# Edge loops of a graph network whose length is read from memory

## The chip, the cores and the metric

The kernel runs on one core of a Trainium2 chip. The core has five engines that run their own instruction streams and meet through semaphores: PE (matrix products, with PEld for its weight loads), DVE (vector work), ACT (activations), POOL (general work, and here the scatters into memory) and SP (which only starts transfers and handles semaphores). The metric is the device time of one execution in microseconds (us). Three timed runs of the kernel before gave 2377.35, 2382.7 and 2387.39 us, so the median is 2382.7 us.

## The reference, cut to what matters

625 nodes have 768 features each, and 20000 edges run from a node `src` to a node `dst`. Two graph attention layers come first (8 heads, then 1 head), and behind them a mixture of experts on the 625 rows. One layer is

```python
fs = (x @ Ws + bs).reshape(-1, H, D)
fd = (x @ Wd + bd).reshape(-1, H, D)
e = leaky_relu(fs[src] + fd[dst], 0.2)
logits = einsum('ehd,hd->eh', e, attn)
m = segment_max(logits, dst)
ex = exp(logits - m[dst])
alpha = ex / segment_sum(ex, dst)[dst]
out = elu(segment_sum(alpha[:, :, None] * fs[src], dst))
```

and a layer normalization. `src` is drawn evenly from the nodes; `dst` is 625 times the square of an even draw, so that low nodes get more edges. The number of edges is fixed at 20000; how they fall on the nodes depends on the data.

## The kernel before, in words

The kernel runs one stage after the other, with a barrier of all engines between them: order and projection of layer 0, edge stage 0, attention 0, projection 1, edge stage 1, attention 1, routing, experts, and a last copy. The weights of the experts are loaded behind these barriers, so no transfer of a later stage starts early.

**Items and octets.** Nodes are cut into 5 tiles of 125 (`P`, `T`). An edge belongs to one of 25 groups, by its dst tile and its src tile (`group`, line 382). The order stage sorts the edges into items of 128 lanes (`EB`), and an item holds edges of one group only, so that a group of n edges takes n/128 items, rounded up. `until` (line 400) is the running sum of the groups' items; its last column is the number of items in use. Items behind that number are padding: their lanes scatter to spare rows behind the table. Eight items are an octet (`G`). `OCTETS` is the worst case, 23 octets: (20000 + 25 * 127) / 128 gives 181 items.

**The order stage.** 40 steps (`lanes`, line 441 on DVE; `to_item`, line 316 on POOL and line 361 on ACT; the products of line 339 on PE) sort the edges with one-hot products. Buffers let POOL run 4 steps ahead of PE (`BUFS`). After step 2 DVE runs `item_words` (lines 453 to 489), a chain of small operations, each of which waits for the one before (`link`, class `Chain`), and so delays its next step. It computes for every item the group, the tiles and `landed_by`, which says how many earlier scatters must have landed before this one may start. `order_dve` ends with the table of scatter rows. The projection follows, with the counting of edges, which runs over all 23 octets before and after the change.

**The edge stage (lines 687 to 864), once per layer.** For every pair j of items:

- PE `rows` (line 748) spreads the local node numbers over the partitions; PE needs no data from the loop for it but a free bank.
- ACT `picks` (line 794) makes the one-hot matrix `pick` of it in two activations.
- PE `sums` (line 764) gathers fs[src] + fd[dst] with 16 products into PSUM, two sets of banks in turn; the set of pair j is free when DVE has read that of pair j-2 (`z_used`).
- DVE, layer 0: `weigh` (line 818) reads PSUM, `head_sums` (line 828) reduces to 8 logits per lane. DVE runs them as weigh(j+1), head_sums(j). Layer 1: `dots` (line 841) does both in one operation per item.
- POOL copies the item's row numbers (`index`, line 719), waits for the logits and for `landed`, and starts the scatter (line 730). SP counts the scatters that landed (lines 707 to 713) into `landed`.

Octet 0 is written out on every engine, and a loop `Fori(1, OCTETS)` does the other 22, one octet a turn; on DVE in layer 0 the loop does 21 and the last octet is written out behind it. At the head of its turn PE loads two words with the tile numbers of the octet from SBUF (`node_tiles`, line 153) and unpacks them; the addresses of its products depend on them. The order of the work is the order written in the code. Behind the loop POOL waits for all scatters (line 743), the barrier follows, and attention loads the table (`pair`, line 895) and starts.

The experts' stage already has loops that end at a register: `final_tile` (line 1419) loads one word from SBUF on each engine, and `Fori(2, end + 1)` (lines 1525, 1610, 1669, 1751) loops to it.

Of the kernel before, what the change touches and what calls it, by code (L numbers as in the profile page):

```python
# [41 lines left out]
OCTETS = -(-((E_GNN + GROUPS * (EB - 1)) // EB) // G)  # L42
INFLIGHT = 5
# [80 lines left out]
def graph_layers(nc, a, gnn, sb, dram, psum, bank, x_rows, ident, eps, before, ones):  # L124
# [11 lines left out]
    landed_by = gb("landed_by", [1, NQI], I32)  # L136
    minus_node = gb("minus_node", [P, 1])
# [15 lines left out]
    def node_tiles(pe, g):  # L153

        words = [pe.value_load(tile_words[0:1, c, bass.ds(g, 1)], min_val=0, max_val=(T - 1) * (8 ** G - 1) // 7)
                 for c in range(2)]
        return [[((word >> (3 * u)) & 7).with_bounds(min_val=0, max_val=T - 1) for u in range(G)] for word in words]

# [6 lines left out]
    for k in range(2):  # L165
# [64 lines left out]
        with stage(nc) as (project, sem):  # L230
# [141 lines left out]
            def order_dve(dve):  # L372
# [80 lines left out]
                def item_words():  # L453
# [14 lines left out]
                    link(nc.vector.tensor_copy(landed_by[:], landed_f[:]))  # L468
                    link(nc.vector.tensor_scalar(item_group[:], item_group[:], float(GROUPS - 1), None, ALU.min))
# [217 lines left out]
        with stage(nc) as (edges, sem):  # L687
# [11 lines left out]
            with nc.Block() as block:  # L699
                @block.sync  # L700
                def _(sp):
                    for lo, hi in APART:
                        sp.dma_start(lin_row[lo:hi].rearrange("p h s -> p (h s)"),
                                     lin_tab[k].rearrange("h s -> (h s)").partition_broadcast(hi - lo)).then_inc(lin_in, 16)

                    sp.sem_inc(landed, 1)
                    for u in range(G):
                        sp.wait_ge(scattered[u], 16)
                        sp.sem_inc(landed, 1)
                    with sp.Fori(1, OCTETS) as g:  # L710
                        for u in range(G):
                            sp.wait_ge(scattered[u], (g + 1) * 16)
                            sp.sem_inc(landed, 1)
                    sp.wait_ge(lin_in, 32)

                @block.gpsimd
                def _(pool):
# [15 lines left out]

                    index(0, 0)
# [4 lines left out]
                    with pool.Fori(1, OCTETS) as g:  # L739
                        for u in range(G):  # L740
                            index((u + 2) % G, g * G + u + 2)
                            scatter(u, g * G + u)
                    pool.wait_ge(landed, OCTETS * G + 1)
# [3 lines left out]
                def _(pe):  # L747
# [34 lines left out]
                    rows(0, 1, 1, False)  # L782
                    tiles = node_tiles(pe, 0)
# [3 lines left out]
                    with pe.Fori(1, OCTETS) as g:  # L787
                        tiles = node_tiles(pe, g)
                        for i in range(4):
                            sums(i, g * 4 + i, tiles, True)  # L790
                            rows(g + i // 2, (i + 2) % 4, g * 4 + i + 2, True)

                @block.scalar
                def _(act):
# [9 lines left out]

                    for i in range(4):
                        picks(i, i, False)
                    with act.Fori(1, OCTETS) as g:
# [4 lines left out]
                def _(dve):  # L812
# [32 lines left out]

                    if H > 1:
                        weigh(0, 0, False)
                        for i in range(4):
                            weigh((i + 1) % 4, i + 1, i == 3)
                            head_sums(i, i, False)  # L850
                        with dve.Fori(1, OCTETS - 1) as g:
                            for i in range(4):
                                weigh((i + 1) % 4, g * 4 + i + 1, True)
                                head_sums(i, g * 4 + i, True)
                        for i in range(4):
                            if i < 3:
                                weigh(i + 1, (OCTETS - 1) * 4 + i + 1, True)
                            head_sums(i, (OCTETS - 1) * 4 + i, True)
                    else:
                        for i in range(4):  # L860
                            dots(i, i, False)
                        with dve.Fori(1, OCTETS) as g:
# [922 lines left out]
```

## Time and profile before

| | us |
|---|---|
| median of 3 runs | 2382.7 |
| lowest and highest run | 2377.35 and 2387.39 |
| profiled execution, its own time | 2378.36 |
| its span | 2376.7 |
| PE busy | 1898.7 (80%) |
| DVE busy | 1396.3 (59%) |
| POOL busy | 946.2 (40%) |
| ACT busy | 752.5 (32%) |

Stages on the span of 2376.7 us, read from the first and last instructions of each: order and projection of layer 0 from 0 to 286.4, edge stage 0 to 653.9, attention 0 and projection 1 to 891.2, edge stage 1 to 1259.2, attention 1, routing and the experts to the end. The busy share of an engine is an average over these stages, and says little about any of them: the stages follow each other without overlap, so each has its own limit. Register, branch and semaphore instructions are not counted as busy; they show under the names PEldq, ACTq, DVEq, POOLq and SPq.

### The profile page before, as it was taken

Reading aid. Unit: us, or ns where it says so; the run is one execution under the profiler, and the core shown is the slowest. Engines: PE = TensorE matmul, PEld = TensorE weight load, DVE = VectorE, ACT = ScalarE, POOL = GpSimd, SP = SyncE. Lnnn points to the kernel's source line nnn. Section 1 sums busy time; section 2 is a strip of 40 time slices with the busy share of each in tenths; the row PEclk is TensorE's granted clock in tenths of the full one; section 3 lists DMA queues with packets and bytes.
Section 4 is the critical chain, followed back from the end, with each engine's and each line's share of the span. In section 5 each row is a group of like instructions: output and inputs, shape, how many; then the busy total and the mean of one; then the engine's idle time right before and its main releaser. Section 6 shows DMA issues by size and latency. Waiting matters only on the chain. (4 is left out here: it accounts for less than half of the span.)

```text
span 2376.7 us, 37610 instructions
## 1 busy us (share of the span) xinstructions
PE 1898.7 (80%) x8604; PEld 1381.4 (58%) x8605; DVE 1396.3 (59%) x1798; ACT 752.5 (32%) x1149; POOL 946.2 (40%) x1193
## 2 busy tenths in 40 slices
PE   0469898888658599888875417999999999999895
PEld 0345577777547357777763315766676666666663
DVE  7977598889779334444443642354635555556552
ACT  1540133333245113333321202233423344235331
POOL 2770056666502005666661134443343343334331
PEclk9999899999878799999997757999999999999998
DMA  9300100000071300000002241137642678746754
GB/s 296 89 1 1 43 3 2 2 2 2 2 169 43 113 0 6 0 0 0 0 0 59 87 157 61 28 114 252 226 145 62 194 251 310 242 149 214 244 182 132
DMA packets 89462, 230.79 MB, mean 97 GB/s; under 512 B 32473, under 2 KB 32975, under 8 KB 88634
## 3 DMA queue, kind: packets, MB, share of 16 engines
q1 hardware_dynamic: 60728, 202.27, 25.6%
q0 software_dynamic: 23216, 23.98, 5.2%
q10 hardware_dynamic: 5472, 3.96, 0.7%
q8 instruction: 25, 0.41, 0.1%
q14 instruction: 21, 0.17, 0.0%
HBM read 199.41 MB, written 32.65 MB: 98 GB/s over the span
## 5 line engine op out<-in xcount | busy, mean ns | idle before, releaser
L730 POOL DMA_INDIRECT logit_tab<-logit,idx x368 | 357.0, 970 | 283.0 <-DVE relu L841 109.4
L1588 PE MATMUL psum<-w,hT 128*128 128x384 f32 x1344 | 454.2, 496 | 0.0
L1588 PEld LDWEIGHTS psum<-w,hT 128*128 128x128 f32 x1344 | 258.9, 194 | 172.1 <-issue 11.3
L774 PE MATMUL psum<-fs_hi,pick 125*128 x736 | 269.4, 366 | 69.5 <-ACT pick L802 67.2
L841 DVE SCALAR_TENSOR_TENSOR relu<-psum,attn_s 128x768 f32<-128x768 f32 x184 | 168.9, 955 | 182.1 <-PE psum L774 171.9
L1110 DVE TENSOR_TENSOR w_lo<-w_in_rows,w_hi 128x1536 fp32r<-128x1536 f32 x96 | 172.5, 1851 | 170.4 <-ACT w_hi L1107 170.4
L774 PE MATMUL psum<-fd_hi,pick 125*128 x736 | 267.1, 363 | 0.0
L797 ACT ACTIVATE away<-psum,minus_node 125x512 f32<-125x512 f32 x184 | 126.6, 688 | 431.2 <-PE psum L757 427.8
L774 PE MATMUL psum<-fd_lo,pick 125*128 x736 | 250.0, 340 | 0.0
L774 PE MATMUL psum<-fs_lo,pick 125*128 x736 | 249.6, 339 | 0.0
L1487 POOL PARTITION_BROADCAST all_rows<-row x112 | 196.6, 1755 | 83.6 <-DMA row<-in_L_ffn_ln_b 66.7
L774 PEld LDWEIGHTS psum<-fs_hi,pick 125*128 125x128 f32 x736 | 139.0, 189 | 109.2 <-issue 101.1
L818 DVE SCALAR_TENSOR_TENSOR relu<-psum,attn_s 128x1536 f32<-128x1536 f32 x92 | 161.3, 1753 | 45.4 <-PE psum L774 45.3
L1503 POOL DMA_INDIRECT total_rows<-y,out_idx x28 | 47.0, 1677 | 348.3 <-DVE y L1733 333.4
L628 PE MATMUL psum<-weights,xT 128*125 128x384 f32 x480 | 166.4, 505 | 12.5 <-DMA weights<-in_L_gnn_Wos 8.5
L1564 PE MATMUL psum<-w_hi,xgT_hi 128*128 128x512 f32 x504 | 154.9, 416 | 19.8 <-DVE xgT_lo L1689 16.1
L774 PEld LDWEIGHTS psum<-fd_hi,pick 125*128 125x128 f32 x736 | 139.1, 189 | 48.2 <-issue 7.9
L719 POOL COPY idx<-slot_row 128x1 int32 (+1 forms) x372 | 72.8, 196 | 233.3 <-POOLq L71 232.2
L1643 ACT COPY hT<-psum 128x512 f32<-128x512 f32 x84 | 43.8, 595 | 373.0 <-PE psum L1575 373.0
L828 DVE TENSOR_REDUCE logit<-relu 128x16 f32<-128x1536 f32 x92 | 160.3, 1743 | 0.0
L1107 ACT CAST w_hi<-w_in_rows 128x1536 fp32r<-128x1536 f32 x96 | 136.7, 1472 | 65.4 <-DMA w_in_rows<-in_L_ffn_fc_w 55.1
L1564 PE MATMUL psum<-w_lo,xgT_hi 128*128 128x512 f32 x504 | 146.9, 400 | 0.0
(299 smaller groups left out, 3059.4 us busy)
## 6 DMA issues: line engine op xcount, KB each, us to landing
w_in_rows<-in_L_ffn_fc_w SPq DMA_DIRECT2D x96, 768.0 KB, 6.5
w<-in_L_ffn_fc_w SPq DMA_DIRECT2D x96, 768.0 KB, 8.1
logit_tab<-absent SPq DMA_DIRECT2D x5, 2187.5 KB
pair<-logit_tab SPq DMA_DIRECT2D x5, 2187.5 KB
logit_tab<-logit,idx POOLq DMA_INDIRECT x368
weights<-in_L_gnn_W1s SPq DMA_DIRECT2D x1, 2304.0 KB
weights<-in_L_gnn_W1d SPq DMA_DIRECT2D x1, 2304.0 KB
weights<-in_L_gnn_Wos SPq DMA_DIRECT2D x1, 2304.0 KB
```

Of the source, the lines that this page charges most:

```text
L628: last = nc.tensor.matmul(half_bank(m)[0:P, 0:HALF], xT[:, kk, t * P:(t + 1) * P], weights[:, c, kk, h * HALF:(h + 1) * HALF], start=(kk = ...
L730: nc.gpsimd.indirect_dma_start(logit_tab[k], bass.IndirectOffsetOnAxis(ap=idx[:, u:u + 1], axis=0), logit[:, u, :], None).then_inc(scatter ...
L774: last = nc.tensor.matmul(psum[0:EB, to + lo:to + hi], pick[:, i, v, side * EB:(side + 1) * EB], parts[side][half][:, bass.ds(tiles[side][ ...
L797: nc.scalar.activation(away[:, i % 2, :], bank[6 + i % 2][0:P, :], ACT.Abs, bias=minus_node[:]).then_inc(away_ok, 1)
L818: nc.vector.scalar_tensor_tensor(out=relu[:, i, :].rearrange("p (v d) -> p v d", v=2), in0=psum[0:EB, 3 * (i % 2) * 512:3 * (i % 2) * 512 ...
L828: nc.vector.tensor_reduce(logit[:, 2 * i:2 * i + 2, :].rearrange("p v h -> p (v h)"), relu[:, i, :].rearrange("p (h d) -> p h d", h=2 * H) ...
L841: last = nc.vector.scalar_tensor_tensor(out=relu[:, i, v * D:(v + 1) * D], in0=psum[0:EB, at:at + D], scalar=0.0, in1=attn_s[:, 1, :], op0 ...
L1107: return nc.scalar.copy(w1_hi[:, c, :], w1_in_rows[:, c % RAW, :])
L1110: return nc.vector.tensor_tensor(w1_lo[:, c, :], w1_in_rows[:, c % RAW, :], w1_hi[:, c, :].bitcast(F32), ALU.subtract)
L1487: nc.gpsimd.partition_broadcast(all_rows[:, n * FF:n * FF + width], row[:, n % 2, 0:width]).then_inc(spread, 1)
L1564: last = nc.tensor.matmul(bank[b][:], part_x[:, c, :], part_w[:, c, b * 512:(b + 1) * 512], start=(c == 0 and n == 0), stop=(c == KD - 1 a ...
L1588: last = nc.tensor.matmul(bank[3 + b][:, 0:HALF], hT[:, c, :], w2[:, c, b * HALF:(b + 1) * HALF], start=(c == 0), stop=(c == KF - 1))
```

## The change

DVE computes one more word in the order stage: `last_octet` = (items in use - 1) >> 3, by three chained operations in `item_words`. Every engine loads it into a register in each edge stage (`last_octet_of`), ahead of its loop and, on ACT, POOL and DVE, ahead of its first work; SP loads it behind the start of its two transfers, PE behind its first two `rows`. The loops run to `last + 1` in place of `OCTETS`, and POOL's final wait counts `last * G + G + 1` landings. In layer 0 DVE's loop is turned by one operation, so that it holds whole octets: written out stand weigh(0..3) with head_sums(0..2), a turn does weigh(4g..4g+3) with head_sums(4g-1..4g+2), and behind the loop stands head_sums of the last pair alone. Operations and their order on DVE are otherwise the same.

```diff
--- before.py
+++ after.py
@@ -40,6 +40,7 @@
 ABSENT = -1e30
 G = 8
 OCTETS = -(-((E_GNN + GROUPS * (EB - 1)) // EB) // G)
+MIN_OCTETS = -(-(-(-E_GNN // EB)) // G)
 INFLIGHT = 5
 FOUR, BUFS, NORM_AT = 4, 4, 12
 APART = ((0, 112), (112, P))
@@ -134,6 +135,7 @@
     slot_row = gb("slot_row", [EB, NQI], I32)
     tile_words = gb("tile_words", [1, 2, NQI // G], I32)
     landed_by = gb("landed_by", [1, NQI], I32)
+    last_octet = gb("last_octet", [1, 1], I32)
     minus_node = gb("minus_node", [P, 1])
     vecs = gb("vecs", [128, 5, D])
     attn_s = gb("attn_s", [128, 2, D])
@@ -155,6 +157,10 @@
         words = [pe.value_load(tile_words[0:1, c, bass.ds(g, 1)], min_val=0, max_val=(T - 1) * (8 ** G - 1) // 7)
                  for c in range(2)]
         return [[((word >> (3 * u)) & 7).with_bounds(min_val=0, max_val=T - 1) for u in range(G)] for word in words]
+
+    def last_octet_of(eng):
+
+        return eng.value_load(last_octet[0:1, 0:1], min_val=MIN_OCTETS - 1, max_val=OCTETS - 1)
 
     flat = counts[:].rearrange("p t n -> p (t n)")
     hot = flat[:, 0:4 * G * P // 2].bitcast(F16).rearrange("e (b s u n) -> e b s u n", b=2, s=2, u=G)
@@ -466,6 +472,9 @@
                     link(nc.vector.tensor_tensor(landed_f[:], landed_f[:], iota_turn[:], ALU.add))
                     link(nc.vector.tensor_scalar(landed_f[:], landed_f[:], 0.0, 1.0, ALU.max, ALU.add))
                     link(nc.vector.tensor_copy(landed_by[:], landed_f[:]))
+                    link(nc.vector.tensor_scalar(one_g[0:1, 0:1], until[0:1, GROUPS - 1:GROUPS], -1.0, None, ALU.add))
+                    link(nc.vector.tensor_copy(last_octet[:], one_g[0:1, 0:1]))
+                    link(nc.vector.tensor_scalar(last_octet[:], last_octet[:], 3, None, ALU.arith_shift_right))
                     link(nc.vector.tensor_scalar(item_group[:], item_group[:], float(GROUPS - 1), None, ALU.min))
                     link(nc.vector.tensor_scalar(item_tile[:, 1, :], item_group[:], float(T), None, ALU.is_ge))
                     for t in range(2, T):
@@ -702,12 +711,13 @@
                     for lo, hi in APART:
                         sp.dma_start(lin_row[lo:hi].rearrange("p h s -> p (h s)"),
                                      lin_tab[k].rearrange("h s -> (h s)").partition_broadcast(hi - lo)).then_inc(lin_in, 16)
+                    last = last_octet_of(sp)
 
                     sp.sem_inc(landed, 1)
                     for u in range(G):
                         sp.wait_ge(scattered[u], 16)
                         sp.sem_inc(landed, 1)
-                    with sp.Fori(1, OCTETS) as g:
+                    with sp.Fori(1, last + 1) as g:
                         for u in range(G):
                             sp.wait_ge(scattered[u], (g + 1) * 16)
                             sp.sem_inc(landed, 1)
@@ -731,16 +741,17 @@
                             logit_tab[k], bass.IndirectOffsetOnAxis(ap=idx[:, u:u + 1], axis=0),
                             logit[:, u, :], None).then_inc(scattered[u], 16)
 
+                    last = last_octet_of(pool)
                     index(0, 0)
                     index(1, 1)
                     for u in range(G):
                         index((u + 2) % G, u + 2)
                         scatter(u, u)
-                    with pool.Fori(1, OCTETS) as g:
+                    with pool.Fori(1, last + 1) as g:
                         for u in range(G):
                             index((u + 2) % G, g * G + u + 2)
                             scatter(u, g * G + u)
-                    pool.wait_ge(landed, OCTETS * G + 1)
+                    pool.wait_ge(landed, last * G + G + 1)
                     pool.sem_inc(go, 1)
 
                 @block.tensor
@@ -780,11 +791,12 @@
 
                     rows(0, 0, 0, False)
                     rows(0, 1, 1, False)
+                    last = last_octet_of(pe)
                     tiles = node_tiles(pe, 0)
                     for i in range(4):
                         sums(i, i, tiles, i >= 2)
                         rows(i // 2, (i + 2) % 4, i + 2, True)
-                    with pe.Fori(1, OCTETS) as g:
+                    with pe.Fori(1, last + 1) as g:
                         tiles = node_tiles(pe, g)
                         for i in range(4):
                             sums(i, g * 4 + i, tiles, True)
@@ -802,9 +814,10 @@
                         nc.scalar.activation(pick[:, i].rearrange("p v e -> p (v e)"), away[:, i % 2, :], ACT.Relu,
                                              scale=-1.0, bias=1.0).then_inc(pick_ok, 1)
 
+                    last = last_octet_of(act)
                     for i in range(4):
                         picks(i, i, False)
-                    with act.Fori(1, OCTETS) as g:
+                    with act.Fori(1, last + 1) as g:
                         for i in range(4):
                             picks(i, g * 4 + i, True)
 
@@ -843,23 +856,21 @@
                                 in1=attn_s[:, 1, :], op0=ALU.max, op1=ALU.mult, accum_out=logit[:, 2 * i + v, :])
                             last.then_inc(z_used, 1)
 
+                    last = last_octet_of(dve)
                     if H > 1:
-                        weigh(0, 0, False)
                         for i in range(4):
-                            weigh((i + 1) % 4, i + 1, i == 3)
-                            head_sums(i, i, False)
-                        with dve.Fori(1, OCTETS - 1) as g:
+                            weigh(i, i, False)
+                            if i:
+                                head_sums(i - 1, i - 1, False)
+                        with dve.Fori(1, last + 1) as g:
                             for i in range(4):
-                                weigh((i + 1) % 4, g * 4 + i + 1, True)
-                                head_sums(i, g * 4 + i, True)
-                        for i in range(4):
-                            if i < 3:
-                                weigh(i + 1, (OCTETS - 1) * 4 + i + 1, True)
-                            head_sums(i, (OCTETS - 1) * 4 + i, True)
+                                weigh(i, g * 4 + i, True)
+                                head_sums((i + 3) % 4, g * 4 + i - 1, True)
+                        head_sums(3, last * 4 + 3, True)
                     else:
                         for i in range(4):
                             dots(i, i, False)
-                        with dve.Fori(1, OCTETS) as g:
+                        with dve.Fori(1, last + 1) as g:
                             for i in range(4):
                                 dots(i, g * 4 + i, True)
         layer.close()
```

## Rows read from the trace of the kernel before

**Rows 1.** Windows: busy us and instruction count of each engine inside both edge loops.

```profile
...
core 0: us, PE busy (x) PEld busy (x) DVE busy (x) ACT busy (x) POOL busy (x), PEclk, DMA share, GB/s
...
332.00:625.00 293.00, 261.70 (x1390) 206.11 (x1390) 260.58 (x155) 101.71 (x154) 180.61 (x312) 1.00 0.02 2
...
908.00:1239.80 331.80, 298.12 (x1582) 234.93 (x1582) 162.12 (x352) 114.95 (x174) 203.90 (x352) 1.00 0.01 0
```

**Rows 2.** Waits inside layer 0's edge loop: us in total, times, longest us.

```profile
...
DVE relu L818 <- PE psum L774: 33.0, 40, 1.5
PE psum L774 <- ACT pick L802: 32.2, 21, 1.6
```

**Rows 3.** Waits inside layer 1's edge loop.

```profile
...
DVE relu L841 <- PE psum L774: 159.0, 83, 3.2
```

**Rows 4.** Timeline of DVE at layer 0's end: start us, us, engine, line, operation, idle before.

```profile
...
610.23 1.76 DVE L818 SCALAR_TENSOR_TENSOR relu<-psum,attn_s 128x1536 f32<-128x1536 f32 x1 [1.45 <-PE psum L774]
...
625.32 1.76 DVE L818 SCALAR_TENSOR_TENSOR relu<-psum,attn_s 128x1536 f32<-128x1536 f32 x1 [1.43 <-PE psum L774]
627.00 1.74 DVE L828 TENSOR_REDUCE logit<-relu 128x16 f32<-128x1536 f32 x1
...
637.20 3.40 DVE L828 TENSOR_REDUCE logit<-relu 128x16 f32<-128x1536 f32 x2
```

**Rows 5.** Timeline of PE at the turn into octet 22, layer 0.

```profile
...
622.13 0.49 PE L774 MATMUL psum<-fs_hi,pick 125*128 x1 [1.51 <-ACT pick L802]
```

**Rows 6.** Line 155, same turn: ns min/median/max, first and last start us.

```profile
...
L155 PEldq TENSOR_LOAD <-tile_words x2: 297/298/300, 620.3 to 621.1; - x2
```

**Rows 7.** Timeline of DVE at layer 1's end.

```profile
...
1214.90 0.96 DVE L841 SCALAR_TENSOR_TENSOR relu<-psum,attn_s 128x768 f32<-128x768 f32 x1 [3.12 <-PE psum L774]
...
1230.07 0.96 DVE L841 SCALAR_TENSOR_TENSOR relu<-psum,attn_s 128x768 f32<-128x768 f32 x1 [3.15 <-PE psum L774]
```

**Rows 8.** Timeline of POOL at layer 0's end: scatters.

```profile
...
630.15 0.97 POOL L730 DMA_INDIRECT logit_tab<-logit,idx  x1 [2.31 <-issue]
...
631.51 0.96 POOL L730 DMA_INDIRECT logit_tab<-logit,idx  x1 [0.19 <-issue]
...
644.46 0.96 POOL L730 DMA_INDIRECT logit_tab<-logit,idx  x1 [0.19 <-issue]
```

**Rows 9.** Line 710, SP's loop end after octets 21 and 22, layer 0.

```profile
...
L710 SPq ALU_OP  x2: 33/33/33, 633.7 to 646.6; - x2
```

**Rows 10.** Line 710 again, octets 21 and 22 of layer 1.

```profile
...
L710 SPq ALU_OP  x2: 32/32/33, 1236.6 to 1251.9; - x2
```

**Rows 11.** Line 1420: one register loaded from SBUF by several engines.

```profile
...
L1420 ACTq TENSOR_LOAD <-last_tile x1: 483/483/483, 1424.2 to 1424.2; - x1
...
L1420 PEldq TENSOR_LOAD <-last_tile x1: 313/313/313, 1424.3 to 1424.3; - x1
...
L1420 ACTq FUSED_REGOPS  x1: 170/170/170, 1424.7 to 1424.7; - x1
```

**Rows 12.** Timeline of ACT at the start of layer 0's edge stage.

```profile
...
287.25 0.69 ACT L797 ACTIVATE away<-psum,minus_node 125x512 f32<-125x512 f32 x1 [1.87 <-PE psum L757]
```

**Rows 13.** Timeline of ACT at the start of layer 1's edge stage.

```profile
...
891.75 0.69 ACT L797 ACTIVATE away<-psum,minus_node 125x512 f32<-125x512 f32 x1 [2.22 <-PE psum L757]
```

**Rows 14.** Timeline of DVE at the end of item_words.

```profile
...
67.69 0.20 DVE L489 CAST column_words<-pair_f 1x96 int32<-1x96 f32 x1
```

**Rows 15.** Timeline of POOL from 50 us: building the edge masks.

```profile
...
71.36 1.66 POOL L316 TENSOR_SCALAR to_item<-slot_item,item_f 125x192 f16<-125x192 f16 x2 [5.66 <-PE psum L339]
...
94.11 69.65 POOL L316 TENSOR_SCALAR to_item<-slot_item,item_f 125x192 f16<-125x192 f16 x52 [0.47 <-PE psum L339]
```

**Rows 16.** Line 787, closing PE's loop of constant end.

```profile
...
L787 PEldq COMPARE_BRANCH  x44: 79/218/253, 317.3 to 1239.8; - x44
```

**Rows 17.** Line 1610, closing PE's loop of register end.

```profile
...
L1610 PEldq COMPARE_BRANCH  x26: 76/208/227, 1517.8 to 2329.9; - x26
```

**Rows 18.** Page, DMA queues: packets, MB, share of 16 engines' span.

```profile
...
q8 instruction: 25, 0.41, 0.1%
```

## The prediction

> **What bounds the kernel now.** The stages follow each other behind barriers, so I read the stretches of the two edge loops by themselves, and not the whole page. First the busy time by stretch: in layer 0 PE is busy 261.7 of 293.0 us and DVE 260.6, in layer 1 PE 298.1 of 331.8 and DVE only 162.1, both at a granted clock of 1.00, the upper level of 2.4 GHz [rows 1]. Two engines near 90% don't say which of them leads, so next the waits. In layer 0 DVE waits for PE's sums 40 times, 33.0 us in all, about twice an octet [rows 2]; in layer 1 83 times, 159.0 us [rows 3]. PE leads in both layers.
>
> PE itself stands still once an octet, 32.2 us over 21 times [rows 2], and the view names ACT's `pick` for it. The timeline shows another cause. The pause before 622.13 is 1.51 us [rows 5], and in it PE loads the two tile words of the new octet, from 620.3 on, 0.8 us apart [rows 6]. The `pick` that PE needs there is that of the pair whose `rows` were done a whole `sums` earlier; the one that ends just before 622.13 belongs to the next pair. So the turn's own instructions on PE lie on the path, and an octet costs what PE's turn costs: DVE's first operation of octets 21 and 22 starts at 610.23 and 625.32 in layer 0, 15.09 us apart [rows 4], and at 1214.90 and 1230.07 in layer 1, 15.17 us [rows 7].
>
> **How many octets go.** That depends on the data, and no view shows it. I drew the reference's edges (seed 0), sorted them into the 25 groups and summed n/128 rounded up: 169 items. The rough count agrees: 20000/128 is 156.25, and half an item of padding in each of 25 groups adds 12.5, so 168.75. (169 - 1) >> 3 is 21: octets 0 to 21 hold edges, 22 of 23. One octet goes from each layer; it holds padding alone.
>
> **What the octet is worth.** Everything up to octet 21 stays in its order, so its work stays where it is, and the stage ends when its last scatter has landed. SP's loop closes after the landings of octets 21 and 22 at 1236.6 and 1251.9 in layer 1: 15.3 us, in agreement with 15.17 on DVE [rows 7, 10]. In layer 0 it closes at 633.7 and 646.6, only 12.9 us [rows 9]. That is too little, and the order on DVE says why. Today head_sums of octet 21's last pair stands behind the first weigh of octet 22 (625.32, after a wait of 1.43 us for PE) and starts at 627.00 [rows 4]; its two scatters start at 630.15, after POOL idled 2.31 us, and at 631.51 [rows 8]. When octet 21 is the last, nothing stands before it: the last two head_sums run back to back, as they do now at 637.20 (3.40 us for two) [rows 4], and the last scatter starts where that of octet 22 starts today, less one octet: 644.46 - 15.1 = 629.4 [rows 4, 8], 2.1 us before 631.51. 12.9 + 2.1 is 15.0. I take 15.1 for layer 0 and 15.3 for layer 1; the low end for layer 0 is 12.9. Behind the last landing come POOL's drain, the barrier and the load of the table, as before, only earlier.
>
> **What is added.** Three chained operations of one element on DVE in `item_words`. The nearest row is the conversion of 96 elements at its end, 0.20 us [rows 14]: 3 x 0.20 = 0.6 us. They are on the path: DVE delays its next mask by them, PE its products, and POOL waits for PE (5.66 us before 71.36); from 94.11 POOL runs without a gap to the end of its 52 remaining operations, 69.65 us [rows 15], so a later start is a later end. The ends are 0 (if the slack before 94.11 takes it up) and 0.9 (half as much again).
>
> A register load at each engine's start of both stages. The same kind of load takes 0.31 us on PE and 0.48 on ACT, and 0.17 us of register work follows [rows 11]; with the gaps about 0.7 us on ACT. DVE, POOL and SP load while nothing is there for them, since PE's first products come later. ACT waits for PE's first `rows` until 287.25 and 891.75 [rows 12, 13], the barriers end at 286.4 and 891.2; so ACT is ready at 287.1 in layer 0 (covered) and 891.9 in layer 1, 0.15 late. PE's load stands before its tile words, which must be unpacked when the first `pick` comes, at 287.25 + 0.69 + 0.63 = 288.6; three loads 0.7 to 0.8 us apart from 286.5 on end at 288.6 to 288.9 [rows 6, 12]. So 0 to 0.3 us a stage; for both I take 0.3, and without any cover it would be 2 x 0.7 = 1.4.
>
> The Trainium skill (Runtime: NRT & Kernel Launch, section "The ~15µs preamble/postamble breakdown") gives about 1.3 us for a register load, from HBM there. By that ACT would be about 0.8 us later in each stage and the sum 1.6 us smaller. The trace has the operation itself, from SBUF, at 0.31 to 0.48 us [rows 11], and that is used.
>
> The loops' ends. PE's branch takes 218 ns at the median with a constant end and 208 ns with a register as end [rows 16, 17], so 42 turns cost nothing more; the spread of the same rows (253 against 208) bounds it at 42 x 0.045 = 1.9 us to either side. The other engines are not late at a turn. In layer 0 DVE's branch moves to the place where it waits 1.43 us for PE anyway [rows 4]. POOL works out the count for its last wait while the last scatter is under way (644.46 to 646.6) [rows 8, 9]. Without that cover it is a few register operations, under 0.2 us.
>
> **The sum.** -15.1 - 15.3 + 0.6 + 0.3 = -29.5 us, against the profiled execution's 2378.36 us: 2348.9. That execution lies 4.3 us below the median of the three runs; the mean of the four is 2381.5, and the next runs are drawn from the same spread. Hence 2381.5 - 29.5 = 2352.
>
> **Rivals.**
>
> *The turn of PE's loop gets dearer (smaller gain).* If the end were read or worked out anew in each turn at the price of a load, 0.30 us [rows 6], 42 turns would give back 12.6 us, since PE's pause lies on the path [rows 5]: 2364.6. Against it speaks that the loops of the experts' stage end at a register too, and their branch is no longer [rows 16, 17]. 4 in 100.
>
> *Every turn of PE waits for its own code (slower).* A turn holds 64 products, 64 weight loads and the address work between them. If the code ahead, longer by some instructions, moved the loop so that its head had to be fetched at each branch back, each of 42 turns would wait for a packet. The larger of the instruction queues moved 25 packets of 16 KB in 0.1% of 16 engines' span, which is 0.001 x 16 x 2376.7 / 25 = 1.5 us each (0.8 to 2.3 by the rounding of the share) [rows 18]. 42 x 1.5 = 64 us more: 2416. It decides the sign from 29.5 / 42 = 0.7 us a turn. Against it: 25 packets in the whole run are fewer than the 44 turns that PE closes [rows 16], so that no turn fetches today, and the shift is small. 4 in 100. The Trainium skill names the mechanism (the same page, section "Instruction fetch mechanics"): a taken branch to a page of code that is not held forces a fetch before execution goes on. By that rule alone the sign would turn; the trace so far bears out that it doesn't happen here.
>
> *The change doesn't do what it says (no difference).* With 177 items or more all 23 octets would run, and only the 0.9 us would be added: 2382.4. My count is 8 items away. 3 in 100. With 168 items or fewer a second octet would go in each layer, about 60 us in all; the count excludes it for these data. 1 in 100.
>
> **How the numbers follow.** The forecast has 88 in 100. Its gain lies between 12.9 + 15.2 - 0.9 - 1.4 - 1.9 = 23.9 and 15.1 + 15.3 + 1.9 = 32.3 us; counted from the lowest run and the highest (2377.35 and 2387.39) that is 2345 to 2363. The range is that, and it leaves out the rivals, 12 in 100, and little of the forecast. About 0.5%, 12 us, can be told from no change. Faster by more: the forecast, the smaller gain and the second octet, 0.93. Within: 0.03. Slower: 0.04.
>
> **What would show it.** Line 730 has 352 scatters (2 x 22 x 8) in place of 368, line 774 2816 products (44 octets x 64). Each edge stage is 15 us shorter, and octets stay 15.1 us apart; if they are further apart, the turn got dearer, and from 0.7 us more the prediction is wrong in sign. In layer 0 the last two head_sums stand back to back, and the last scatter starts close behind; if that stage is shorter by 13 us only, the step on DVE's order was wrong. The masks of the order stage end 0.6 us later. ACT's first operation of layer 1 starts some 0.7 us behind the barrier.

## The result, and the profile after

| | before | after |
|---|---|---|
| median, us | 2381.64 (4 runs, 2377.35 to 2387.39) | 2348.4 (4 runs, 2343.09 to 2352.17) |
| profiled execution, its own time | 2378.36 | 2346.27 |
| edge stage 0, barrier to barrier | 367.4 | 351.3 |
| edge stage 1 | 368.0 | 352.4 |
| everything else of the span | 1641.3 | 1641.0 |

The ratio is 0.9857, with an interval of [0.9827, 0.9887]: 34 us, between 27 and 41. The predicted 2352 lies 3.6 us above the median, inside the range. Of the 32.1 us between the two profiled executions the edge stages hold 31.7. The other stages differ by up to 3 us each in both directions and cancel.

The page of the kernel after. First the span, then a DMA queue (packets, MB, share), then two groups (count, busy us, mean ns, idle before):

```profile
...
span 2344.7 us, 36830 instructions
...
q8 instruction: 25, 0.41, 0.1%
...
L740 POOL DMA_INDIRECT logit_tab<-logit,idx x352 | 342.5, 973 | 268.4 <-DVE relu L854 105.7
...
L785 PE MATMUL psum<-fs_hi,pick 125*128 x704 | 257.7, 366 | 67.5 <-ACT pick L814 63.7
```

352 scatters in place of 368, 704 products of each of four kinds, so 2816, and the instruction queue at 25 packets as in [rows 18].

Waits in layer 0's edge loop from 309.43 to 602.34 us (us in total, times, longest), after, and DVE's in the same stretch before (the sums of [rows 2] are over a longer one):

```profile
...
DVE relu L831 <- PE psum L785: 29.9, 20, 1.7
PE psum L785 <- ACT pick L814: 27.8, 18, 1.6
```

```profile
...
DVE relu L818 <- PE psum L774: 31.7, 39, 1.5
```

PE's pause is 1.5 us each time, as before. DVE waits 29.9 us against 31.7; the 19 waits that are missing were short ones. DVE at the end of layer 0, then of layer 1, as in [rows 4, 7]:

```profile
...
594.76 1.76 DVE L831 SCALAR_TENSOR_TENSOR relu<-psum,attn_s 128x1536 f32<-128x1536 f32 x1 [1.56 <-PE psum L785]
...
609.94 1.76 DVE L831 SCALAR_TENSOR_TENSOR relu<-psum,attn_s 128x1536 f32<-128x1536 f32 x1 [1.58 <-PE psum L785]
...
621.76 3.40 DVE L841 TENSOR_REDUCE logit<-relu 128x16 f32<-128x1536 f32 x2
```

```profile
...
1182.86 0.96 DVE L854 SCALAR_TENSOR_TENSOR relu<-psum,attn_s 128x768 f32<-128x768 f32 x1 [3.15 <-PE psum L785]
...
1198.08 0.96 DVE L854 SCALAR_TENSOR_TENSOR relu<-psum,attn_s 128x768 f32<-128x768 f32 x1 [3.23 <-PE psum L785]
```

The octets of these rows are 15.18 and 15.22 us apart. Over a whole stage the median distance is 15.14 in layer 0 and 15.16 in layer 1, against 15.12 and 15.13 before, so the turn is nearly the same. In layer 0 the last two head_sums run as one block of 3.40 us straight behind the last weigh, as they did before, one octet earlier. POOL's last two scatters of layer 0:

```profile
...
627.66 0.98 POOL L740 DMA_INDIRECT logit_tab<-logit,idx  x1 [0.20 <-POOL idx L729]
...
629.02 0.97 POOL L740 DMA_INDIRECT logit_tab<-logit,idx  x1 [0.19 <-issue]
```

The last scatter starts at 629.02 (predicted: 629.4, [rows 8]); the operation behind POOL's last wait, which sees its landing, starts at 631.2.

Each edge stage can be cut into three pieces: from the barrier to DVE's first operation, from there to DVE's end, and from there to the next barrier. In us:

| | layer 0 before | after | | layer 1 before | after | |
|---|---|---|---|---|---|---|
| barrier to DVE's first operation | 7.95 | 7.42 | -0.53 | 7.55 | 7.24 | -0.31 |
| DVE, first start to last end | 346.25 | 331.34 | -14.91 | 343.57 | 328.93 | -14.64 |
| DVE's end to barrier | 13.20 | 12.54 | -0.66 | 16.88 | 16.23 | -0.65 |

The middle piece is the octet. The third is new: it is the drain of POOL, an operation that ends the edge stage's code on POOL, behind its last scatter. These are lines 699 and 708, the end of the edge stage's block, before and after (ns min/median/max, first and last start):

```profile
...
L699 POOLq DRAIN  x2: 6432/6434/6437, 646.7 to 1252.0; - x2
```

```profile
...
L708 POOLq DRAIN  x2: 5773/5778/5783, 631.3 to 1219.8; - x2
```

It is 0.65 us shorter in both layers. The first piece is TensorE's clock. The granted clock (the last column but two) stood at 0.50 (1.2 GHz) from 286.4 to 290 us in both executions. In the next five us, before and after, PE is busy all the time, and the clock averages 0.57 before and 0.70 after, on its way to 1.00 (2.4 GHz):

```profile
...
290.00:295.00 5.00, 5.00 (x20) 4.21 (x19) 0.65 (x1) 0.37 (x1) 0.00 (x0) 0.57 1.00 280
```

```profile
...
290.00:295.00 5.00, 5.00 (x23) 4.34 (x22) 1.18 (x1) 0.93 (x2) 0.00 (x0) 0.70 0.92 258
```

It is no work of the change: with the same loads, the kernels e1, e3 and e4 below had 7.93 to 8.00 us there in layer 0, and e2, which has no loads, 7.50.

### The profile page after: what moved, and what is told of

It reads as the page before. It is cut to its first block and busy times, and to the rows that moved or that the text cites. A ratio compares the mean times of both kernels' runs of the same rounds, so it can differ in the third digit from the quotient of the medians.

```text
span 2344.7 us, 36830 instructions
## 1 busy us (share of the span) xinstructions
PE 1867.8 (80%) x8460; PEld 1361.6 (58%) x8461; DVE 1375.6 (59%) x1777; ACT 743.8 (32%) x1133; POOL 934.0 (40%) x1161
## 3 DMA queue, kind: packets, MB, share of 16 engines
q10 hardware_dynamic: 5472, 3.96, 0.6%
## 5 line engine op out<-in xcount | busy, mean ns | idle before, releaser
L740 POOL DMA_INDIRECT logit_tab<-logit,idx x352 | 342.5, 973 | 268.4 <-DVE relu L854 105.7
L785 PE MATMUL psum<-fs_hi,pick 125*128 x704 | 257.7, 366 | 67.5 <-ACT pick L814 63.7
L854 DVE SCALAR_TENSOR_TENSOR relu<-psum,attn_s 128x768 f32<-128x768 f32 x176 | 161.6, 955 | 174.5 <-PE psum L785 162.7
L785 PE MATMUL psum<-fd_hi,pick 125*128 x704 | 254.9, 362 | 0.0
L785 PE MATMUL psum<-fd_lo,pick 125*128 x704 | 238.9, 339 | 0.0
L785 PE MATMUL psum<-fs_lo,pick 125*128 x704 | 238.6, 339 | 0.0
L785 PEld LDWEIGHTS psum<-fs_hi,pick 125*128 125x128 f32 x704 | 133.0, 189 | 105.5 <-issue 97.6
L831 DVE SCALAR_TENSOR_TENSOR relu<-psum,attn_s 128x1536 f32<-128x1536 f32 x88 | 154.3, 1753 | 43.5 <-PE psum L785 41.6
L785 PEld LDWEIGHTS psum<-fd_hi,pick 125*128 125x128 f32 x704 | 132.8, 189 | 44.3 <-issue 5.3
L841 DVE TENSOR_REDUCE logit<-relu 128x16 f32<-128x1536 f32 x88 | 153.3, 1743 | 0.0
```

The source lines that it names most:

```text
L740: nc.gpsimd.indirect_dma_start(logit_tab[k], bass.IndirectOffsetOnAxis(ap=idx[:, u:u + 1], axis=0), logit[:, u, :], None).then_inc(scatter ...
L785: last = nc.tensor.matmul(psum[0:EB, to + lo:to + hi], pick[:, i, v, side * EB:(side + 1) * EB], parts[side][half][:, bass.ds(tiles[side][ ...
L831: nc.vector.scalar_tensor_tensor(out=relu[:, i, :].rearrange("p (v d) -> p v d", v=2), in0=psum[0:EB, 3 * (i % 2) * 512:3 * (i % 2) * 512 ...
L841: nc.vector.tensor_reduce(logit[:, 2 * i:2 * i + 2, :].rearrange("p v h -> p (v h)"), relu[:, i, :].rearrange("p (h d) -> p h d", h=2 * H) ...
L854: last = nc.vector.scalar_tensor_tensor(out=relu[:, i, v * D:(v + 1) * D], in0=psum[0:EB, at:at + D], scalar=0.0, in1=attn_s[:, 1, :], op0 ...
```

## The experiments

Theory: the gain is one octet of 15.1 us from each edge stage, and the code that reads the word costs under 1 us. Rivals: the code or the shifted loops themselves make the difference, or the turn of PE's loop is not what an octet costs.

**e1: all of the change, but the word says 22.** In `item_words`:

```diff
-link(nc.vector.tensor_scalar(one_g[0:1, 0:1], until[0:1, GROUPS - 1:GROUPS], -1.0, None, ALU.add))
+link(nc.vector.tensor_scalar(one_g[0:1, 0:1], until[0:1, GROUPS - 1:GROUPS], 0.0, float(8 * OCTETS - 1), ALU.mult, ALU.add))
```

> All of the change stays (the word in memory, the loads, the register ends, the turned loop on DVE), but the word says 22, so that all 23 octets run. Theory (the gain is the one octet a layer, the rest costs about 0.9 us): 0.9 us above the kernel before, some 2382.5 us, and the edge stages as long as before (367.4 and 368.0 us). Rival (part of the gain of 33 us comes from the turned loop or the register ends, since 33 is more than the 29.5 of the sum): 3 us or more below the kernel before, with the gain inside the edge stages.

Measured: 2390.21 us against 2387.43, ratio 1.0016 [0.9997, 1.0035], so -0.7 to +8.4 us. The gain is gone once the octet is back. The edge stages of the profiled execution take 367.7 and 370.5 us, against 367.4 and 368.0 before, so no part of the gain is left in them. (In the second, the clock stood at 0.50 from 1078.4 to 1081.8 us with PE in its loop as in other turns, and one octet took 16.67 us.) The price of reading the word is at most some us; the predicted 0.9 lies inside.

**e2: the kernel before, with 22 octets as a constant in the edge stages.**

```diff
+EDGE_OCTETS = OCTETS - 1
...
-                    with pe.Fori(1, OCTETS) as g:
+                    with pe.Fori(1, EDGE_OCTETS) as g:
```

and so on every engine, with DVE's shortened loop of layer 0 and POOL's last wait.

> The kernel before with the edge stages' loops ending at a constant 22 octets: nothing loaded, no word computed, DVE's loop as before. Theory: 15.1 + 15.3 = 30.4 us below the kernel before, about 2351.2 us (ratio 0.987), and 0.9 us faster than the changed kernel; layer 0's last two head_sums run back to back and its edge stage is about 15 us shorter, since the written-out last octet has the same order. Rival (the turned loop or the register ends give something): 3 us or more slower than the changed kernel.

Measured: 2354.38 us, ratio 0.9881 [0.986, 0.990], which overlaps that of the change. Its median lies 6 us above that of the change, the sign of the rival; but the two were measured in different series, and each lies 33 us below the kernel before of its own (33.05 and 33.24). The profiled executions tell them apart better: the edge stages take 351.3 and 352.5 us, the change's 351.3 and 352.4, so the turned loop and the register ends give nothing.

DVE's spans are 331.21 and 328.57 against 331.34 and 328.93, but the second span of e2 also holds 3.4 us at a clock of 0.50 (1056.2 to 1059.6 us, one octet of 16.60). The median distance of octets in layer 1 leaves that out: it is 15.13 us before and in e2, where the loops end at a constant, and 15.16 in the change and in e1, e3, e6 and e7 (within 0.01), where they end at a register. A register end costs about 0.03 us a turn there, 0.6 us in 21 turns. In layer 0 the difference is 0.01 to 0.02 us, as small as that between before and e2. Both sides of the theory hold: the octet is the gain, and the mechanism is nearly free.

**e3: ten octets fewer.** The word lowered by 10, `MIN_OCTETS` to 2; the edges of octets 12 to 21 are left out.

```diff
+link(nc.vector.tensor_scalar(last_octet[:], last_octet[:], 10, None, ALU.subtract))
```

> The changed kernel with the word lowered by 10, so that 12 octets run in each layer; the edges of octets 12 to 21 are left out of the logits. Theory (every octet costs what the PE turn costs, 15.13 us, whether it holds edges or padding): 20 x 15.13 = 303 us below the changed kernel, about 2046 us. Rival (an octet of edges costs something else than the octet of padding that was removed, by its scatters' waits for earlier ones): off that by 20 us or more, that is 14.1 or 16.1 us an octet.

Measured: 2054.95 us, ratio 0.8621 [0.8601, 0.8641]. DVE's spans are 180.04 and 177.16 us, so an octet is (331.34 - 180.04) / 10 = 15.13 us in layer 0 and 15.18 in layer 1, against 15.09 and 15.17 predicted from one pair of rows each [rows 4, 7]. The time is 9 us above the 2046 expected. POOL's drain was 7.90 us here, 2.1 longer than with 22 octets, which makes 4.3 us of it; outside the edge stages the profiled execution was 7.2 us longer than the change's, which is not explained.

**e6 and e7: 16 and 20 octets.** As e3, with 6 and 2 in place of 10 and `MIN_OCTETS` 6, to see the drain at other counts.

> The changed kernel with the word lowered by 6, so that 16 octets run in each layer; the edges of octets 16 to 21 are left out of the logits. For POOL's drain at the end of the edge stage, which took 6.43 us after 23 octets, 5.78 after 22 and 7.90 after 12. Theory (a sawtooth in the number of scatters that rises by 0.65 us an octet and falls back by some 8.6 us): 5.78 - 6 x 0.65 = 1.9 us. Rival (no relation to the number beyond these three): any other. The edge stages are 6 x 15.15 us shorter apart from that.

> The changed kernel with the word lowered by 2, so that 20 octets run in each layer; the edges of octets 20 and 21 are left out of the logits. Theory of the sawtooth: POOL's drain takes 5.78 - 2 x 0.65 = 4.5 us. Rival: any other. The edge stages are 2 x 15.15 us shorter apart from that.

Measured, one run each: 2162.69 us with 16 octets and 2251.6 with 20. POOL's drain at the edge stages' end (line 709 in all three) in e3, e7 and e6:

```profile
...
L709 POOLq DRAIN  x2: 7897/7902/7907, 481.8 to 920.3; - x2
```

```profile
...
L709 POOLq DRAIN  x2: 4467/4472/4477, 603.2 to 1156.0; - x2
```

```profile
...
L709 POOLq DRAIN  x2: 1853/1858/1863, 543.4 to 1031.4; - x2
```

With 96, 128, 160, 176 and 184 scatters in a stage the drain takes 7.90, 1.86, 4.47, 5.78 and 6.43 us: 0.65 us more per octet of 8 from 16 octets on, and a fall of some 8.7 us somewhere between 12 and 16. Both layers agree within 10 ns each time, so it goes by the scatters of the stage itself. It doesn't go by the stage's length: e4 and e5 below have 176 scatters in stages 29 and 10 us shorter, and the same 5.78 us. So 0.65 us of each stage's gain follows from where 22 and 23 lie on this line. Why it falls back is not shown.

**e4: each tile word loaded once.** To see whether PE's turn sets the octet, the loop's two loads are left out; the words of octet 1, loaded once in octet 0, stay in the registers `coming` and are unpacked in every turn, so all later octets gather from the tiles of octet 1.

```diff
...
-                        tiles = node_tiles(pe, g)
+                        words = [pe.snap(r, min_val=0, max_val=(T - 1) * (8 ** G - 1) // 7) for r in coming]
+                        tiles = [[((word >> (3 * u)) & 7).with_bounds(min_val=0, max_val=T - 1) for u in range(G)]
+                                 for word in words]
```

> The changed kernel with PE's two tile words loaded once, before the loop, and copied from registers in each turn: octets 2 to 21 use the tile numbers of octet 1, so that they gather from other node tiles; the work is the same in amount. Theory (PE's pause of 1.5 us at each turn is the load of the two words and their register work): the pause falls to 0.2 us or less, an octet takes 13.6 to 13.8 us, 42 x 1.4 = 59 us below the changed kernel, about 2290 us. Rival (the pause is the wait for ACT's pick, as the view of waits names it): an octet stays at 15.1 us and the time within 5 us of the changed kernel.

Measured: 2291.11 us, ratio 0.9613 [0.9592, 0.9634]. Octets are 13.7 us apart in layer 0 and 13.8 in layer 1. DVE at the start of two turns in layer 0, 13.62 us apart, and waits in its loop from 309.43 to 575 us:

```profile
...
542.60 1.76 DVE L840 SCALAR_TENSOR_TENSOR relu<-psum,attn_s 128x1536 f32<-128x1536 f32 x1 [0.16 <-PE psum L785]
...
556.22 1.76 DVE L840 SCALAR_TENSOR_TENSOR relu<-psum,attn_s 128x1536 f32<-128x1536 f32 x1
```

```profile
...
PEld psum L785 <- issue: 19.0, 76, 0.4
...
DVE relu L840 <- PE psum L785: 1.0, 6, 0.2
```

DVE now stands still 1.0 us in all: it leads layer 0 itself. The pause that the wait view of before puts down to ACT's `pick` [rows 2, 5] is gone, although ACT was not touched. The two loads, at the place where they stood, cost 1.4 us a turn, on the path.

**e5: the next octet's words loaded during the turn.** Behind the `rows` that follow the second and the third `sums`, one word each, into registers that the head of the next turn unpacks as in e4. `fetch(c, g)` is `pe.reg_load(coming[c], tile_words[0:1, c, bass.ds(g, 1)])`.

```diff
...
 for i in range(4):
     sums(i, g * 4 + i, tiles, True)
     rows(g + i // 2, (i + 2) % 4, g * 4 + i + 2, True)
+    if i in (1, 2):
+        fetch(i - 1, g + 1)
```

> The changed kernel, with PE loading the two tile words of the next octet inside the turn, behind its second and third sums, and copying them at the head of the turn. Nothing is left out. Theory (the pause at the turn is the load, and PE's sequencer is far enough ahead of the products inside a turn to hide it): octets 13.6 to 13.8 us apart as with the words loaded once, 55 to 59 us below the changed kernel, about 2291 us (ratio to the kernel before 0.961 to 0.963). Rival (the loads cost the same wherever they stand, since the sequencer has no lead): octets stay at 15.1 us, about 2348 us (0.986).

Measured: 2333.93 us, ratio 0.9785 [0.9762, 0.9808]. It beats both kernels, but octets are 14.63 us apart: 0.5 of the 1.4 us is saved, and neither expectation came true. PE in one turn (x2 is a `rows`; the product behind it opens a `sums`), and the loads of that time:

```profile
...
567.73 0.38 PE L768 MATMUL psum<-row,ident 128*125 x2
568.13 0.49 PE L785 MATMUL psum<-fs_hi,pick 125*128 x1
...
571.24 0.38 PE L768 MATMUL psum<-row,ident 128*125 x2
571.82 0.49 PE L785 MATMUL psum<-fs_hi,pick 125*128 x1 [0.20 <-issue]
...
574.92 0.38 PE L768 MATMUL psum<-row,ident 128*125 x2
575.75 0.49 PE L785 MATMUL psum<-fs_hi,pick 125*128 x1 [0.45 <-issue]
```

```profile
...
L799 PEldq TENSOR_LOAD <-tile_words x2: 308/308/308, 571.0 to 574.9; - x2
```

From `rows` to `sums` it is 0.40 us where no load stands between (567.73 to 568.13), 0.58 and 0.83 where one does, with PE idle 0.20 and 0.45. So both loads of 0.31 us still show.

**e8 and e9: the same loads inside the `sums`,** behind the eighth and behind the fourth of its 16 products. `between` names the word and the octet; e9 has `lo == 0`.

```diff
...
                 last = nc.tensor.matmul(...)
+        if between and v == 0 and lo > 0:
+            pe.reg_load(coming[between[0]], tile_words[0:1, between[0], bass.ds(between[1], 1)])
```

> e5_words_ahead with its two loads of a turn moved from behind the second and the third sums' rows into the middle of these sums, behind the eighth of their 16 products. In e5 each load stands in front of a sums, where the sequencer also has two waits and the address work of that sums (the load starts at 574.9, the next product only at 575.75, 0.45 us after PE ran dry). Theory A: it is that place that is short of lead; in the middle of a sums nothing else stands between two products, so the load of 0.30 us is hidden but for 0.0 to 0.2 us: octets 13.7 to 14.1 us apart, 2295 to 2312 us. Theory B: the sequencer is never ahead of PE by a load, wherever it stands: octets stay 14.6 us apart, 2334 us.

> The same, but each load behind the fourth of the 16 products, that is behind the four products of 512 columns (0.24 us apart) and in front of those of 256 (0.12 us apart). Theory A: as e8_words_mid_sums or a little better, since the products ahead of the load are the long ones: octets 13.7 to 14.0 us apart, 2295 to 2308 us. Theory B: octets 14.6 us apart, 2334 us.

Measured: e8 2338.51 us, ratio 0.9792 [0.977, 0.9813]; e9 2335.01, 0.9782 [0.9759, 0.9805]. Octets are 14.63 us apart in both. Theory A falls: between these places it makes no difference. Median time from one `rows` to the next in layer 1, over some 14 turns each; pairs with a load in them are marked (the row of each kernel begins with another of the four pairs):

| | four pairs of a turn, us | sum |
|---|---|---|
| after (two loads at the head) | 3.22, 3.46, **4.98**, 3.50 | 15.16 |
| e4 (no load) | 3.46, 3.61, 3.50, 3.22 | 13.79 |
| e5 (in front of `sums`) | **3.69, 3.92**, 3.54, 3.48 | 14.63 |
| e8 (mid `sums`) | **3.98, 3.68**, 3.45, 3.51 | 14.62 |
| e9 (early in `sums`) | **3.96, 3.68**, 3.46, 3.54 | 14.64 |

In e5, e8 and e9 the four pairs sum to 0.83 to 0.85 us more than without a load, so each load costs PE about 0.42 us at each of the three places. At the head of the turn the two cost 1.37: about 0.5 more. The unpacking that there waits for them is the likely reason; no run takes it out by itself. In e8 the loss is split over short pauses, and in e9 the products show none above 0.11 us; it stands at the weight loads, whose instructions come from the same stream (PEldq) as the register load. One product of e8, two weight loads of e9 around a register load, and e9's waits from 309.43 to 575 us:

```profile
...
575.30 0.38 PE L785 MATMUL psum<-fs_hi,pick 125*128 x1 [0.18 <-issue]
```

```profile
...
573.92 0.19 PEld L785 LDWEIGHTS psum<-fd_lo,pick 125*128 125x128 f32 x1
574.51 0.19 PEld L785 LDWEIGHTS psum<-fs_hi,pick 125*128 125x128 f32 x1 [0.40 <-issue]
```

```profile
...
PEld psum L785 <- issue: 44.5, 182, 0.4
...
DVE relu L837 <- PE psum L785: 17.8, 53, 0.6
```

PEld stands still 44.5 us in that stretch "for issue", against 19.0 in e4, and DVE again waits for PE. A reader who looks only at PE's own pauses would call e9's loads hidden.

The Trainium skill (Advanced Engine Details and Errata, "Engine Queue Depths") gives TensorE a queue of 64 entries on this chip. By that alone the stream could run far enough ahead of PE to cover a load. The 0.42 us at each place don't bear it out here; why the stream has no such lead is not shown.

## Why the prediction was right

**One octet from each edge stage: right.** 22 of 23 ran, from the count of 169 items, and e1 and e2 show from both sides that it makes the gain.

**15.1 and 15.3 us for it: right within 0.7.** DVE's spans shrank by 14.91 and 14.64 us. The correction of layer 0 was right in its mechanism: SP's landings were 12.9 us apart [rows 9], but DVE's part of the stage got shorter by 14.91, since the last two head_sums run back to back one octet earlier. (The whole stage got shorter by 16.1 us, with the drain and the clock.) In layer 1 I took the distance of the landings, 15.3; DVE's own distance, 15.17, was nearer. The 0.5 us that are missing to an octet in layer 1 are about what the turns there got dearer by the register ends (e2).

**"POOL's drain, the barrier and the load of the table, as before": wrong by 1.3 us.** The drain became 0.65 us shorter in each stage. It is the one gain of the change that the sum lacks, and no row of one execution could give its size, since it has one count of scatters only.

**Three DVE operations at 0.6 us on the path: right for the masks, at 0.4 us; not seen in the stage.** The timeline of DVE after:

```profile
...
63.18 0.14 DVE L475 TENSOR_SCALAR one_g<-until 1x1 f32<-1x1 f32 x1
63.35 0.14 DVE L476 CAST last_octet<-one_g 1x1 int32<-1x1 f32 x1
63.53 0.14 DVE L477 TENSOR_SCALAR last_octet<-last_octet 1x1 int32<-1x1 int32 x1
63.71 0.26 DVE L478 TENSOR_SCALAR item_group<-item_group 128x192 f32<-128x192 f32 x1
```

63.71 - 63.18 is 0.53 us for the three, 0.14 us of work each. POOL's first masks before, and its first and last after, show how much of it arrives:

```profile
...
51.25 14.45 POOL L316 TENSOR_SCALAR to_item<-slot_item,item_f 125x192 f16<-125x192 f16 x14 [30.94 <-DVE slot_item L439]
```

```profile
...
51.83 14.44 POOL L322 TENSOR_SCALAR to_item<-slot_item,item_f 125x192 f16<-125x192 f16 x14 [24.35 <-DVE slot_item L445]
...
95.07 69.70 POOL L322 TENSOR_SCALAR to_item<-slot_item,item_f 125x192 f16<-125x192 f16 x52 [0.47 <-PE psum L345]
```

From the start of the first mask to the end of the last it is 112.51 us before (94.11 + 69.65 - 51.25, [rows 15]) and 112.94 after. It is 112.52 in e2, which computes no word, 112.93 in e1 with the same three operations, and 113.17 in e3, which has a fourth. So the three cost 0.42 us on the path of the masks, as the step was worked out. Behind them it is lost from view: the order and projection stage ends at 286.4 in both executions, and between 284.8 and 289.4 in the others.

**Register loads at 0.3 us in the two stages: right where the clock was up, covered in the profiled execution.** ACT's first operation in layer 1, against [rows 13], and the loads (line 163):

```profile
...
874.74 0.69 ACT L809 ACTIVATE away<-psum,minus_node 125x512 f32<-125x512 f32 x1 [2.47 <-PE psum L768]
```

```profile
...
L163 ACTq TENSOR_LOAD <-last_octet x2: 289/386/483, 286.4 to 874.0; - x2
...
L163 PEldq TENSOR_LOAD <-last_octet x2: 304/310/317, 286.5 to 874.1; - x2
...
L163 ACTq FUSED_REGOPS  x2: 165/169/173, 287.0 to 874.3; - x2
```

In layer 0 ACT starts at 287.22, as before: covered. In layer 1 it starts 0.84 us behind the barrier of 873.9, where it stood 0.55 behind that of 891.2 before. That looks like the load, but e2, which loads nothing, is just as late. PE's first `rows` and `sums` of layer 1, before, after, in e2 and in e1:

```profile
...
891.31 0.78 PE L757 MATMUL psum<-row,ident 128*125 128x256 f16 x4 [3.24 <-PEq L71]
893.33 0.79 PE L774 MATMUL psum<-fs_hi,pick 125*128 x1 [1.25 <-ACT pick L802]
```

```profile
...
874.04 1.08 PE L768 MATMUL psum<-row,ident 128*125 128x256 f16 x4 [3.23 <-PEq L72]
876.33 0.79 PE L785 MATMUL psum<-fs_hi,pick 125*128 x1 [1.20 <-ACT pick L814]
```

```profile
...
872.25 1.08 PE L758 MATMUL psum<-row,ident 128*125 128x256 f16 x4 [3.24 <-PEq L72]
874.53 0.79 PE L775 MATMUL psum<-fs_hi,pick 125*128 x1 [1.20 <-ACT pick L803]
```

```profile
...
893.70 0.77 PE L768 MATMUL psum<-row,ident 128*125 128x256 f16 x4 [3.23 <-PEq L72]
896.06 0.79 PE L785 MATMUL psum<-fs_hi,pick 125*128 x1 [1.59 <-ACT pick L814]
```

In all four PE had idled 3.2 us before. After and in e2 the clock stood at 0.50 (1.2 GHz) when the stage began; the four products of `rows` take 1.08 us in place of 0.78, and the first `sums` follows 2.29 and 2.28 us behind their start: the load is covered. In the kernel before and in e1 it was still at 1.00 (2.4 GHz) in the first 0.4 us of the stage. There the `sums` follows after 2.02 us without the load and after 2.36 with it: 0.3 us late, as worked out. The Trainium skill (Runtime: NRT & Kernel Launch, "The ~15µs preamble/postamble breakdown") has 1.3 us for register loads of a few words from HBM; the loads here, of one word from SBUF, took 0.29 to 0.48 us on these two engines.

**The loops' ends at 0: right within the bound of 1.9 us.**

```profile
...
L799 PEldq COMPARE_BRANCH  x42: 79/218/247, 316.7 to 1207.6; - x42
```

The median is 218 ns with a constant [rows 16] and 218 with a register. The turns of layer 1 got dearer by 0.03 us each all the same, 0.6 us in all (e2). It stands at the head of the turn: the pair with the two loads takes 4.95 us at the median before and in e2, 4.98 in the change and in e1. The rival of a dearer turn at 0.30 us (2364.6) falls with that, and that of code fetched in each turn (2416) with the 25 packets. The rival without a saved octet falls with the 352 scatters; e1 is what it would have looked like.

**"PE's turn bounds the octet": right, and shown by e4,** where the octet shrank by 1.4 us when the two loads left. My reading against the wait view, that the pause is the loads' and not ACT's `pick`, held.

**How close the sum came, and what stays open.** The profiled pair differs by 32.1 us, and the edge stages hold 31.7 of them: 29.55 by the octets, 1.3 by the drains and 0.84 by the clock at the stages' starts. The sum said 29.5. That it came so close is in part luck: it set the octets 0.85 us too high and the added code at 0.9, and it lacked the drains and the clock, which go the other way. The measured gain of 27 to 41 us is wider than any of these terms, so the runs' times can't tell them apart; the traces can.

## What to carry to other kernels

A loop run to the worst case is worth its last turn's distance on the engine that leads, read at the place where the order of work will be the new end, and reading the end from memory cost some 1.0 to 1.4 us here by the traces (0.4 for the word, 0.6 in the turns of layer 1, up to 0.4 at the stages' starts). The wait view names the semaphore that came last by the profile, not the engine's own instructions: where an engine stands still at the head of a turn, look at its register instructions first, and take them out once to see. Moving the register loads within PE's stream saved only 0.5 of 1.4 us here; the rest was paid at all three places tried.

## What the runs showed of the hardware

- POOL's drain behind indirect scatters depends on how many there were: 1.86, 4.47, 5.78 and 6.43 us with 128, 160, 176 and 184, but 7.90 with 96.
- A register load on PE's stream cost about 0.42 us of PE's time at each of the three places inside the turn, though a turn has 64 products beside which it could run; the load itself takes 0.31.
- The time until TensorE's granted clock is back at 1.00 (2.4 GHz) behind a barrier moved an edge stage by half a us from one execution to another (0.57 or 0.70 on average in the same five us).
- Three small operations on DVE's chain in the order stage, 0.14 us of work each, made POOL's last mask 0.42 us later.
